# Local attention with another layout of heads, one function table, and a Newton step for the reciprocal roots

### What is the reference?

```python
def l2norm(t):
    return t / jnp.clip(jnp.linalg.norm(t, axis=-1, keepdims=True), 1e-12)

def rotate_half(x):
    x1, x2 = jnp.split(x, 2, axis=-1)
    return jnp.concatenate([-x2, x1], axis=-1)

def _layer(x, wqkv, qs, ksc, wo, ...):
    h = shift_token(x)                      # second half of the channels one token back
    q, k, v = to_heads(split(h @ wqkv, 3))
    q = l2norm(q) * qs
    k = l2norm(k) * ksc
    q = q * cos * scale + rotate_half(q) * sin * scale
    k = k * cos / scale + rotate_half(k) * sin / scale
    # each window of 128 queries against its own and the previous window's keys
    sim = einsum('bhwid,bhwjd->bhwij', q * 8.0, look_around(k))
    attn = softmax(where(mask, -max, sim))
    o = einsum('bhwij,bhwjd->bhwid', attn, look_around(v))
    x = x + o @ wo
    ...                                     # layer norm, gated MLP
```

### What was edited?

The columns of `wq` and `wk` are permuted so that a 128x512 bank of queries or keys is four groups of 128 columns (r, h): heads 4r to 4r+3 lie on four blocks of 32 partitions, and h says which half of the head. A half rotation then pairs columns of two groups on the same partition; the product with `rot64` goes, and sums over a half head use `blk32`. Query and key are multiplied straight out of PSUM by tables (`rot`) that GpSimd prepares with the learned scales in them, for layer 0 in the mixing stage and for layer 1 in the MLP between. Keys are divided by their norm; a query's norm goes into the scale of the exponential instead. The softmax's division moves from the probabilities to the output, through a spread of the reciprocals by transposes. Scores use 32-row tiles. ScalarE keeps one function table (`LN_EXP`) through the stage, and VectorE applies one Newton step to the roots, which are now 128x264 elements. Projections read `YL` directly, the window that has only keys and values takes no query steps, and the mixing stage loses a scratch buffer. The functions of the diff whose bodies are not shown before are whole here but for their unchanged lines; removed lines are mostly left out, since the old functions stand above.

```diff
+def rotary_tables(pool, sem, src, dst, gam):
+    for x in range(2):
+        up = 1.0 if x else 8.0
+        for h in range(2):
+            pool.tensor_scalar(dst[:, x, 0, h, :], src[:, 2 * x, :], gam[:, x, h:h + 1], up, ALU.mult, ALU.mult).then_inc(sem, 1)
+            pool.tensor_scalar(dst[:, x, 1, h, :], src[:, 2 * x + 1, :], gam[:, x, h:h + 1], -up if h else up, ALU.mult,
+                               ALU.mult).then_inc(sem, 1)
+    pool.wait_ge(sem, 8)
...
+        p_s = s.ps("p_s", (P, 4, 512))
+        p_j, p_t, p_o, p_x = (s.ps(n) for n in ("p_j", "p_t", "p_o", "p_x"))
...
+        def tokens(i, k):
+            return YL[:, k, BACK + off(i) - k:BACK + off(i) - k + WIN]
+        def grouped(bank):
+            return bank.rearrange("p (r h n) -> p r h n", r=2, h=2)
+        def k_bank(i):
+            return p_s[:, 2 * i, :] if i <= skip else p_j[:, :]
+        def q_bank(i):
+            return p_s[:, 1, :] if i == skip else p_j[:, :]
+        def v_bank(i):
+            return p_s[:, 3, :] if i < skip else p_j[:, :]
+        def turned_table(x, c, i):
+            return rot[:, x, c, :, WIN + off(i):2 * WIN + off(i)].rearrange("p (o h) n -> p o h n", o=1).to_broadcast([P, 2, 2, WIN])
...
+                def key_sums(i):
+                    pool.wait_ge(s_sqk, i + 1)
+                    pool.wait_ge(s_ss, i)
+                    pool.tensor_tensor(s2[:, :, :], sqk[:, :, 0, :], sqk[:, :, 1, :], ALU.add).then_inc(s_s2, 1)
+                    pool.wait_ge(s_k2, 2 * i + 2)
+                    pool.wait_ge(s_ke, i)
+                    for h in range(2):
+                        ins = pool.tensor_tensor(kr[:, :, h, :], kc[:, :, h, :], ks[:, :, 1 - h, :], ALU.add)
+                    ins.then_inc(s_kr, 1)
+                def query_sums(i):
+                    a = att(i)
+                    pool.wait_ge(s_q2, 2 * a + 2)
+                    pool.wait_ge(s_sc, a)
+                    for h in range(2):
+                        ins = pool.tensor_tensor(qt[:, :, h, :], qc[:, :, h, :], qs[:, :, 1 - h, :], ALU.add)
+                    ins.then_inc(s_qe, 1)
+                def expand(i):
+                    a = att(i)
+                    pool.wait_ge(s_rs, a + 1)
+                    pool.wait_ge(s_sp, a)
+                    pool.tensor_copy(rse[:, :, :], rs[:, :].rearrange("p (b r o) -> p b r o", b=4, o=1).to_broadcast([P, 4, 2, DH])).then_inc(s_rse, 1)
+                for i in range(skip + 1):
+                    key_sums(i)
+                query_sums(skip)
+                for i in own:
+                    if i + 1 < n_win:
+                        key_sums(i + 1)
+                        query_sums(i + 1)
+                    expand(i)
...
+                def project_k(i):
+                    if i > skip:
+                        pe.wait_ge(s_ve, i)
                     for m in range(HM):
                         for k in range(DK):
+                            ins = pe.matmul(k_bank(i)[:, m * WIN:(m + 1) * WIN], wk[:, k, m * P:(m + 1) * P], tokens(i, k),
...
-                def squares(i, x):
-                    pe.wait_ge(s_sq, upto(i, 2, x + 1))
-                    pe.wait_ge(s_n, upto(i, 2, x))
-                    pe.matmul(p_ss[:, :], g["blk64"][:, :], sq[:, x, :], start=True, stop=True).then_inc(s_ss, 1)
-
-                def turn(i, x):
-                    pe.wait_ge(s_x1, upto(i, 2, x + 1))
-                    pe.wait_ge(s_rt, upto(i, 2, x))
-                    pe.matmul(p_ro[:, :], g["rot64"][:, :], xe[:, x, :], start=True, stop=True).then_inc(s_ro, 1)
...
+                def key_norms(i):
+                    pe.wait_ge(s_s2, i + 1)
+                    pe.wait_ge(s_n2, i)
+                    pe.wait_ge(s_out, max(0, att(i) - 1))
+                    pe.matmul(p_x[:, 0:KW], g["blk32"][:, :], s2[:, :, :].rearrange("p r n -> p (r n)"), start=True, stop=True).then_inc(s_ss, 1)
+                def query_norms(i):
                     a = att(i)
+                    pe.wait_ge(s_sqq, a + 1)
+                    pe.wait_ge(s_n2, i)
+                    for r in range(2):
+                        for h in range(2):
+                            ins = pe.matmul(p_x[:, KW + r:KW + HEADS:2], sqq[:, r, h, :], g["blk32"][:, 0:P:32], start=(h == 0), stop=(h == 1))
+                    ins.then_inc(s_rp, 1)
+                def scores(i):
+                    a = att(i)
+                    pe.wait_ge(s_qe, a + 1)
+                    pe.wait_ge(s_ke, i + 1)
+                    pe.wait_ge(s_ex, HEADS * a)
+                    mk = mask[:, 3 if kslot(i) else 2 if off(i) else 1 - skip, :].rearrange("p (o n) -> p o n", o=1).to_broadcast([P, 2, KW])
+                    for b in range(4):
+                        pe.matmul(p_s[:, b, :], idb[:, :], mk, start=True, stop=False)
+                    for r in range(2):
+                        for h in range(2):
+                            for b in range(4):
+                                rows_ = slice(32 * b, 32 * b + 32)
+                                ins = pe.matmul(p_s[:, b, r * KW:(r + 1) * KW], qt[rows_, r, h, :], kt[rows_, r, h, :, :], start=False,
+                                                stop=(r == 1 and h == 1), tile_position=(32 * b, 0))
+                    ins.then_inc(s_sc, 1)
...
+                    for x in range(2):
+                        vs = vslot(i if kslot(i) == x else i - 1)
+                        for r in range(2):
+                            h = 4 * r + b
+                            ins = pe.matmul(p_o[64 * r:64 * r + 64, b * WIN:(b + 1) * WIN], v[:, vs, h * DH:(h + 1) * DH],
+                                            pt[:, b % 2, r, x, :], start=(x == 0), stop=(x == 1), tile_position=(0, 64 * r))
                     ins.then_inc(s_o, 1)
...
+                def spread(i):
+                    a = att(i)
+                    pe.wait_ge(s_rse, a + 1)
+                    if i + 1 < n_win:
+                        pe.wait_ge(s_n2, i + 2)
+                    for m in range(HM):
+                        ins = pe.transpose(p_x[:, m * WIN:(m + 1) * WIN], rse[:, m, :, :].rearrange("p r e -> p (r e)"), g["ident"][:, :])
+                    ins.then_inc(s_sp, 1)
...
+                for i in own:
+                    n, more = i + 1, i + 1 < n_win
+                    if more:
+                        project_k(n)
+                    if i > skip:
+                        output(i - 1)
+                    transposes(i, 0)
                     if more:
                         project_q(n)
+                    transposes(i, 1)
+                    values(i, 0)
+                    if more:
+                        key_norms(n)
+                    transposes(i, 2)
+                    values(i, 1)
+                    if more:
+                        query_norms(n)
                         project_v(n)
+                    transposes(i, 3)
+                    values(i, 2)
+                    spread(i)
+                    values(i, 3)
+                    if more:
+                        scores(n)
+                output(n_win - 1)
...
+                act.preload_act_table_set(LN_EXP)
+                def square_k(i):
+                    act.wait_ge(s_pk, i + 1)
+                    act.wait_ge(s_s2, i)
+                    act.activation(sqk[:, :, :, :], grouped(k_bank(i)), ACT.Square).then_inc(s_sqk, 1)
+                def square_q(i):
+                    act.wait_ge(s_pq, att(i) + 1)
+                    act.wait_ge(s_rp, att(i))
+                    act.activation(sqq[:, :, :, :], grouped(q_bank(i)), ACT.Square).then_inc(s_sqq, 1)
                 def roots(i):
+                    a = att(i)
+                    act.wait_ge(s_n2, i + 1)
+                    act.wait_ge(s_rk, 3 * i)
+                    act.wait_ge(s_rq, a)
+                    own_n = slice(0, KW + HEADS if i >= skip else KW)
+                    act.activation(ry[:, own_n], n2[:, own_n], ACT.Ln, scale=float(2 ** LN_SHIFT)).then_inc(s_ln, 1)
+                    act.wait_ge(s_ln, 2 * i + 1)
+                    act.activation(ry[:, own_n], ry[:, own_n], ACT.Exp, scale=-0.5, bias=g["bias"][:, 1:2]).then_inc(s_ln, 1)
...
+                def exps(i, b):
+                    a = att(i)
+                    act.wait_ge(s_nm, 4 * a + b + 1)
+                    act.wait_ge(s_tr, 4 * max(0, a - 1) + b + 1 if a else 0)
+                    act.wait_ge(s_rs, a)
+                    for r in range(2):
+                        h = 2 * b + r
+                        act.activation(pr[:, b, r, :], p_s[:, b, r * KW:(r + 1) * KW], ACT.Exp, bias=nm[:, h:h + 1], scale=rq[:, h:h + 1],
+                                       accum_out=sm[:, h:h + 1]).then_inc(s_ex, 1)
...
+                def spread(i):
+                    a = att(i)
+                    act.wait_ge(s_sp, a + 1)
+                    act.wait_ge(s_oe, a)
+                    act.activation(rb[:, :, :], p_x[:, :].rearrange("p (m n) -> p m n", m=HM), ACT.Copy).then_inc(s_rb, 1)
...
```

(177 more changed lines are left out.)

337 lines of the change are left out of this document (110 added, 227 removed).

### What did one profiled run look like?

One profiled execution on the slowest core, in us unless ns is written; L12 is line 12 of the kernel. 1 busy time (PEld: TensorE's weight loads), 2 busy tenths in 40 slices (PEclk: granted clock), 3 DMA queues, 4 the chain that ended last, 5 costly groups with the idle time before them and its releaser, 6 DMA issues. The chain is left out here.

```text
span 1036.8 us, 12377 instructions; the slowest of 8 cores (1022.9 to 1036.8 us)
## 1 busy us (share of the span) xinstructions
PE 846.2 (82%) x4440; PEld 533.1 (51%) x4440; DVE 458.8 (44%) x1019; ACT 402.9 (39%) x844; POOL 94.1 (9%) x113
## 2 busy tenths in 40 slices
PE   4796289999966899968989948388997796999597
PEld 2372134444423787856545513155765564766465
DVE  0538256774233444462315543425664222655322
ACT  1320055555543323322132234355663334675331
POOL 0005000000000000000000000033221003232000
PEclk9975589999997889886898988789999898999889
DMA  7249910000030000000100005040000000000000
GB/s 214 102 147 153 213 26 3 1 3 2 1 122 1 2 1 1 1 0 2 41 1 0 1 23 221 27 147 1 1 2 1 0 1 1 1 1 2 1 0 26
DMA packets 29660, 38.63 MB, mean 37 GB/s; under 512 B 5096, under 2 KB 20200, under 8 KB 29472
## 3 DMA queue, kind: packets, MB, share of 16 engines
q1 hardware_dynamic: 29600, 37.84, 13.4%
HBM read 31.81 MB, written 5.92 MB: 36 GB/s over the span
## 5 line engine op out<-in xcount | busy, mean ns | idle before, releaser
L770 ACT ACTIVATE ca_pt<-ca_p_s 128x512 f32<-128x512 f32 (+3 forms) x192 | 84.5, 494 | 115.5 <-PE ca_p_s L687 95.8
L786 DVE TENSOR_REDUCE ca_mp<-ca_p 128x1 f32<-128x512 f32 (+3 forms) x152 | 77.7, 556 | 37.9 <-PE ca_p L664 29.4
L684 PE MATMUL ca_p_s<-ca_qs,ca_ks 99*128 99x512 bf16 (+3 forms) x192 | 59.9, 340 | 24.7 <-DMA ca_qs<-ca_mt 24.5
L664 PE MATMUL ca_p<-ca_ks,ca_qs 96*128 96x512 bf16 (+3 forms) x152 | 54.2, 364 | 9.1 <-DVE ca_mp L786 5.9
L1447 PE MATMUL lo_p_o<-lo_pt,lo_v 128*64 128x128 f32 x320 | 43.5, 279 | 7.1 <-DVE lo_pt L1622 4.3
L1538 ACT ACTIVATE lo_pr<-lo_p_s,lo_nm 128x256 f32<-128x256 f32 x80 | 36.8, 472 | 31.2 <-DVE lo_nm L1606 31.2
L1447 PEld LDWEIGHTS lo_p_o<-lo_pt,lo_v 128*64 128x64 f32 x320 | 33.8, 136 | 28.1 <-issue 12.1
L684 PEld LDWEIGHTS ca_p_s<-ca_qs,ca_ks 99*128 99x128 bf16 x192 | 19.7, 104 | 49.6 <-issue 26.5
L699 PE MATMUL ca_p_o<-ca_pt,ca_vg 128*32 128x512 f32 (+3 forms) x384 | 41.6, 506 | 0.1
L1606 DVE TENSOR_REDUCE lo_nm<-lo_p_s 128x2 f32<-128x512 f32 x40 | 25.8, 685 | 32.7 <-PE lo_p_s L1422 32.7
L1378 PE MATMUL lo_p_q<-lo_gx,g_lo_wq 128*128 128x128 f32 x176 | 25.6, 307 | 15.2 <-POOL lo_gx L1354 15.2
(11 more groups left out here) (329 smaller groups left out, 1802.4 us busy)
## 6 DMA issues: line engine op xcount, KB each, us to landing
part_dram<-sp_part SPq DMA_DIRECT2D x12, 256.0 KB, 2.5
g_ml_w<-in_mlp_w_dram SPq DMA_DIRECT2D x2, 1536.0 KB, 11.2
ca_qs<-part_dram SPq DMA_DIRECT2D x18, 128.0 KB, 12.9
ca_ks<-part_dram SPq DMA_DIRECT2D x18, 128.0 KB, 13.8
v_dram<-sp_v SPq DMA_DIRECT2D x2, 1024.0 KB, 4.8
g_wmod<-in_wmod_dram SPq DMA_DIRECT2D x1, 1536.0 KB, 11.3
ca_vg<-v_dram SPq DMA_DIRECT2D x3, 512.0 KB, 15.0
g_tab<-in_tab_dram SPq DMA_DIRECT2D x1, 1536.0 KB, 9.3
```

What stands on the lines that cost most here:

```text
L664: ins = pe.matmul(bank[:, 0:c1 - c0], qs[r][0:R0, j, t * P:(t + 1) * P], ks[r][0:R0, j, c0:c1], start=True, stop=not diag)
L684: ins = pe.matmul(p_s[j][:, c0:512], ks[u][0:R0 + 3, j, kt * P:(kt + 1) * P], qs[u][0:R0 + 3, j, n * 512 + c0:(n + 1) * 512], start=True, ...
L770: act.activation(pt[:, x % 2, j, c0:512], p_s[j][:, c0:512], ACT.Exp).then_inc(s_ex, 1)
L786: dve.tensor_reduce(mp[:, t, c, j:j + 1], bank[:, 0:c1 - c0], AX_X, ALU.max).then_inc(s_mx[n % 2], 1)
```

### How fast was the old version?

| | |
|---|---|
| time, three runs | 1045.13, 1085.62 (median), 1090.78 us |
| profiled execution | 1038.82 us, span of its slowest core 1036.8 us |
| spans of the 8 cores | 1022.9 to 1036.8 us |
| busy: TensorE, VectorE, ScalarE, GpSimd | 846.2 (82%), 458.8 (44%), 402.9 (39%), 94.1 us (9%) |
| first product of the two window stages | 673.1 us |
| last value product of the two window stages | 972.2 us |

### Faster or slower?

The edit saved 5.6% of the run time.

The kernel after takes 989.86 us (median of four runs, 983.15 to 1011.98) against 1065.38 us for the kernel before (median of four, 1040.42 to 1090.78). The medians mix executions in which one half of the chip ran at a lower clock; without those, on both sides, the ratio is 0.944, with a 95% interval of 0.934 to 0.954. The profiled executions, 983.15 against 1038.82 us, have spans of 981.4 and 1036.8 us on the same core, core 1: 55.4 us less.

The account below looks back on a forecast made before the run. The prediction took the chain over VectorE and ScalarE to kt as the new limit; 11 us in steady state, 12 in layer 0's way in and 4 in layer 1 made 27 off 1039 us: 1012 us, range 990 to 1050.

Parts of the forecast that it names:

- the new limit: Steady window: norms, Ln, Exp, Newton step and kt close the loop in about 18.7 us, longer than TensorE's work.
- the steady gain: Attended windows of both layers: 1.4 us less over each of eight periods, 11 us.
- TensorE's own sum: Steady window: TensorE would need some 17 us after the change, against about 20 us before.
- Norm sums: Steady window on TensorE: most squares' sums go, 2.2 us; small key and query norm products add about 1 us.
- rotations: Steady window on TensorE: the rotation products go, 24.3 us over 11 windows or 2.2 us each.
- The scores: Steady window on TensorE: twice as many pieces of half the rows, may cost up to 2 us more than 2.3 us.
- The ways in: First product to first value product: layer 0 from 39.3 to 27 us, 12 us less; layer 1 4 us less.
- the overlap of value products: Steady window on TensorE: alternating column halves may overlap the 4.35 us of value products better, worth up to 1.5 us.
- The clock of the steady windows: Rival: TensorE waits, its clock falls, a window takes 22.5 us, the kernel about 1062; slower by over 2% 0.12.
- The tables that GpSimd prepares: Mixing stage and MLP between: preparing the tables on GpSimd should hide, at no cost.

### Why the size was wrong, and the direction right

The forecast was 1012 us with a range of 990 to 1050, a gain of 27 us on a profiled execution of 1039. Measured were 989.86 us, a hair below the range, and a ratio of 0.944 (0.934 to 0.954); the profiled executions differ by 55 us, twice the forecast gain. About 8 of these 55 us are spread between runs ahead of the changed code; the window stages and what lies between and behind them gave 47 us.

**The main cause.** TensorE set the pace of the attended windows before and after, and it lost 2.7 us of 20.2 in each. The rotation products (1.9 us) are gone, and four value products take 0.59 us instead of 1.02 since they lie in both column halves (1.7 us over a window); all other items of the window together cost 0.9 us more than before. With four value products in one half again, all else as after, the window went from 17.5 to 19.2 us and the kernel to 1000.15 us (ratio 0.967). With two products of the rotations' size put back alone, it went to 19.2 us and the kernel to 995.83 us (0.961). A kernel with all the work of the kernel after, only the order within the value groups changed, took 984.61 us (0.951). The 2.7 us a window are about 27 us over both layers; 19 us more came from the two ways in. The Trainium skill, "TensorEngine Tiling (Array Packing)", Key Properties, says that tiles work independently and can load weights and multiply in parallel; by that rule two column halves overlap, and the trace agrees (0.59 against 1.02 us).

**The step that failed: the new limit.** The forecast said that TensorE would need 17 us but that the chain through norms, Ln, Exp, the Newton step and kt would close only in 18.7. The window took 17.5 us, and kt was ready 0.1 us before TensorE had finished the work in front of the mask product that waits for it. Without the Newton step the window stayed at 17.5 us with kt ready 1.5 us early. So the chain closes in 17.4 us at most, and was counted at least 1.3 us too long. The three instructions of the Newton step explain 0.8 of that: by a row of 1.36 us per 512 elements they come to 2.1 us, and they took 0.43 us each, 1.3 together. That row was slow for a reason of its own, see the last section. Where the rest was lost is open. The two limits lie so close that a delay of the chain is paid at once: with the two table loads put back, one of them in the chain, the window grew by 1.25 us. With the chain at 18.7 us the steady gain was forecast as 11 us; eight periods of 2.7 us are 22, and first and last windows of the two layers add 5 to 6.

**TensorE's own sum was right by luck in part.** "Some 17 us" against 17.5 measured hides terms that miss in both directions. Norm sums were forecast to save 1.2 us (2.2 gone, about 1 added) and saved 0.3, rotations 2.2 and saved 1.9, and the wait of 0.6 us for the exponentials was not in the sum. The scores, feared to cost up to 2 us more, cost 0.2 less.

**The ways in.** Layer 0 from the first projection to the first value product fell from 39.3 to 29.8 us, where 27 were forecast: 9.5 us instead of 12. From the last work of the mixing stage on XS to that first projection it is another 2.1 us (20.8 to 18.7), without memsets and a copy ahead of it, which the forecast had counted in, so the 12 us are close. Layer 1 was forecast to give 4 us and gave 9.8 in the profiled run (29.4 to 19.6 us), or 8.2 with the 21.2 us that it took wherever the clock was 0.92 and not 1.00 (two cores of the same execution, and most cores of three other kernels with the same preparation). That term was not derived from rows, and is the second that was mis-sized. It holds a part that the forecast didn't name: TensorE's granted clock over this way in was 0.81 before and 1.00 after. A mean of 0.81 over 26.9 us is 10.2 us at the lower level, so up to 5 of the 9.8 us can be the clock (an estimate from these rows; where TensorE waits for another engine a low clock costs nothing). What each other part (memsets, smaller Ln and Exp, table loads, fewer steps) gave was not taken apart. Only two were run: without the Newton step layer 0 reaches its first value product 3.6 us earlier (at a clock of 0.91 instead of 0.86 from the first projection on) and layer 1 1.4 us (19.6 to 18.2, at a clock of 1.00 in both), and the one table in the kernel before gave 2.0 us of layer 1's way in, part of it by the clock (0.81 to 0.86).

**What held.** The removal of the rotations, put at 2.2 us, and the overlap of value products, put at up to 1.5 us, were the right terms, measured 1.9 and 1.7. The feared doubling of the scores did not come: sixteen products of 32 rows take 1.94 us, where eight of 64 rows took 2.1. The clock of the steady windows stayed at 1.00. The tables that GpSimd prepares hid as forecast, or nearly: the MLP between is 1.0 us longer, and no run shows whether they are the cause.

**The table and the Newton step.** In the kernel before, the one table alone gave 4 us (ratio 0.996) and nothing in the steady windows, since its loads lay in the shadow of TensorE, which was busy throughout. In the kernel after, putting the loads back cost 1.25 us a window and brought the kernel to 1004.64 us (0.969). The table didn't bring the gain of the new layout, but without it about a third of that gain (17 of 47 us) would not have shown. The Newton step, bought with it, costs nothing in the steady window; without it the kernel took 978.91 us (0.945), 6 us less than the 0.951 above, and the traces show this on the ways in.

### What carries over to other kernels?

When the limiting engine loses work, price the next chain by rows of the same kind at the same size, and check what else ran during the row you borrow. An item that is free in the shadow of a saturated engine has a price once that engine is relieved, so test it on both sides. In this kernel products of 64 output rows cost little more than half (0.59 against 1.02 us for four) when one group uses both column halves; lay heads out so that each group of products holds both. Before explaining a stretch that opens a stage, look at its granted clock.

### What did the runs show of the hardware?

A `scalar_tensor_tensor` on 128x512 in SBUF took 0.69 us in the first window of the kernel before and a median of 1.60 us in all; in the slow cases GpSimd's product of two SBUF tiles ran at the same time (timeline of DVE, then of POOL):

```profile
689.71 0.69 DVE L1599 SCALAR_TENSOR_TENSOR lo_qt<-lo_tb,lo_n 128x512 f32<-128x512 f32 x1 [2.79 <-ACT lo_n L1526]
...
760.05 1.60 DVE L1599 SCALAR_TENSOR_TENSOR lo_qt<-lo_tb,lo_n 128x512 f32<-128x512 f32 x1 [0.64 <-ACT lo_n L1526]
```

```profile
759.84 1.26 POOL L1364 TENSOR_TENSOR lo_tb<-lo_tb,lo_ta 128x512 f32<-128x512 f32 x1
```

Of the eleven in that execution eight took 1.60 to 1.61 us; each had started while GpSimd's product ran and ended 0.55 us after it (761.65 against 761.10 here). A ninth started 0.1 us ahead of GpSimd's product. It took 0.69 us, and the product took 1.71 instead of 1.27:

```profile
700.67 0.69 DVE L1599 SCALAR_TENSOR_TENSOR lo_qt<-lo_tb,lo_n 128x512 f32<-128x512 f32 x1 [0.82 <-ACT lo_n L1526]
```

```profile
700.76 1.71 POOL L1364 TENSOR_TENSOR lo_tb<-lo_tb,lo_ta 128x512 f32<-128x512 f32 x1
```

So the rows look like the later one waiting for the earlier, and not like both running slower. No run isolates this; that the two share a way to SBUF is a reading of the coincidence.

Order within a group of four value products made no difference (0.59 and 0.60 us), only whether the group held both halves.

A table load takes 1.28 us and the next activation starts 0.02 us behind it (884.05 + 1.28 against 885.35). The Trainium skill, "ScalarE: Activation LUTs", section on what a table load costs, gives the same 1283 ns and a drain of about 1380 ns on top. The second part is not in this trace, and the measured 1.25 us a window for two loads, one of them hidden, goes with the load alone.

In the profiled run after, the mixing stage's products had a granted clock of 0.81, a mean between the two levels of 1.2 and 2.4 GHz; in a kernel that differs only in the order of four value products much later they had 1.00 (10 us of each, core 1):

```profile
631.00:641.00 10.00, 10.00 (x21) 4.25 (x20) 1.51 (x3) 2.39 (x4) 6.01 (x7) 0.81 0.17 55
```

```profile
624.60:634.60 10.00, 10.00 (x25) 4.37 (x23) 3.18 (x4) 2.39 (x4) 7.34 (x8) 1.00 0.00 0
```

TensorE was busy throughout in both, and the scan to the first value product took 84.1 against 81.3 us. Such 3 us are why stretches were compared and not only totals.
